# A transformer layer on eight cores: attention with one more pipeline slot, two heads per projection bank, and part of the softmax on GpSimd

### What is the reference?

```python
# x: (4, 8192, 1024); 16 heads of 64; latent 256; hidden 3072
q  = x @ Wq + bq
kv = (x @ Wdown + bdown) @ Wup + bup          # k, v per head
q, k = apply_rope(q), apply_rope(k)           # same angle for all heads of a token: cancels in the scores
att = softmax(einsum('bthd,btgd->bthg', q, k) / 8)   # over the heads g of one token
out = einsum('bthg,btgd->bthd', att, v)
x = layernorm(x + out @ Wout + bout)
h = silu(x @ w_gate.T / 127) * (x @ w_up.T / 127)
x = layernorm(x + h @ w_down.T / 127)
```

### What does the change do?

Attention gets one more slot of distance between the stages: in slot i, weighing is of chunk i-2, output projection of i-3 and transposition of i-4. The uses of the projection banks are listed anew: q and k of two heads share a bank (256 columns each), and the uses of a slot fall in two parts, one after the scores and one after the output projection. The subtraction of the maximum, the weighing by the reciprocal sum, and the root of the layer norms (a power of -0.5) are on GpSimd. ScalarE no longer loads the table set for Ln in the feed-forward part. The weights of the down projection are loaded and used in another order.

```diff
-QTR = [
-    [("lat", 0, 0), ("lat", 1, 0), ("q", 0, 0), ("q", 1, 0), ("q", 2, 0), ("q", 3, 0)],
...
+HALVES = [
+    ([("lat", 0, 0), ("lat", 1, 0)], [("q", 0, 0), ("k", 0, 0), ("k", 1, 0)]),
+    ([("q", 1, 0), ("v", 0, 0), ("v", 0, 1)], [("q", 2, 0), ("q", 3, 0)]),
+    ([("q", 4, 0), ("k", 2, 0), ("k", 3, 0)],
+     [("v", 1, 0), ("q", 5, 0), ("v", 1, 1), ("k", 4, 0), ("v", 2, 0)]),
+    ([("q", 6, 0), ("k", 5, 0), ("k", 6, 0)],
+     [("v", 2, 1), ("q", 7, 0), ("k", 7, 0), ("v", 3, 0), ("v", 3, 1)]),
 ]
...
-    return kind == "lat" or (kind == "q" and a % 4 != 3) or (kind == "k" and a % 2 == 1)
+    return kind == "lat" or (kind == "q" and a != 3) or (kind == "k" and a >= 2)
...
 # TensorE, project: two heads e of a pair a into one bank
+                        for e in range(2):
+                            for c in range(8):
+                                o = a * 1024 + c * 128 + e * 64
+                                for hf in range(2):
+                                    mm = pe.matmul(
+                                        PR[n % 3][64 * hf:64 * hf + 64, 256 * e:256 * e + 256],
+                                        wq[:, o:o + 64], x3[:, c, hf],
+                                        start=(c == 0), stop=(c == 7))
...
 # TensorE, scores(c)
-                    if c >= 2:
-                        pe.wait_ge(a_av, c - 1)
                     if c >= 3:
-                        pe.wait_ge(v_wo, 2 * (c - 2))
+                        pe.wait_ge(a_av, c - 2)
+                    if c >= 4:
+                        pe.wait_ge(v_wo, 2 * (c - 3))
...
 # TensorE, one slot
                     if i >= 0:
                         scores(i)
-                    st, n0, uses = quarter_of(i)
-                    for j, (kind, a, b) in enumerate(uses):
-                        project(n0 + j, st, kind, a, b)
-                    if i >= 1:
-                        weigh_values(i - 1)
-                    if i >= 2:
-                        project_out(i - 2)
-                    if i >= 3:
-                        turn(i - 3)
+                    first, then = halves_of(i)
+                    for u in first:
+                        project(*u)
+                    if i >= 2:
+                        weigh_values(i - 2)
+                    if i >= 3:
+                        project_out(i - 3)
+                    for u in then:
+                        project(*u)
+                    if i >= 4:
+                        turn(i - 4)
...
 # ScalarE, one slot
+                    if i >= 0:
+                        pick_even(i)
+                    for u in first:
+                        if on_act(u[2], u[3]):
+                            evict(*u)
+                    if i >= 4:
+                        normalise(i - 4)
+                    if i >= 2:
+                        collect(i - 2)
+                    if i >= 5:
+                        turned(i - 5)
+                    if i >= 0:
+                        exps(i)
+                    for u in then:
+                        if on_act(u[2], u[3]):
+                            evict(*u)
...
 # VectorE, one slot
+                    if i >= 1:
+                        sums(i - 1)
+                    if i >= 0:
+                        pick_odd(i)
+                    for u in early:
+                        evict(*u)
+                    if i >= 1:
+                        turn(i - 1, 0)
+                        turn(i - 1, 1)
+                    if i >= 3:
+                        residual(i - 3, 0)
+                    if i >= 1:
+                        turn(i - 1, 2)
+                    if i >= 3:
+                        residual(i - 3, 1)
+                    if i >= 1:
+                        turn(i - 1, 3)
+                    for u in late[:1]:
+                        evict(*u)
+                    if i >= 3:
+                        scale_of(i - 3)
+                    for u in late[1:]:
+                        evict(*u)
...
 # VectorE, eviction of a pair of heads of q or k
+                    ve.tensor_tensor(o[:, 2 * a:2 * a + 2],
+                                     PR[n % 3][:, :].rearrange("p (g n t) -> p g n t", g=2, t=2),
+                                     b2.broadcast_to([128, 2, 128, 2]), ALU.add).then_inc(v_pr, 1)
...
 # GpSimd
+                def probs(c):
...
+                    gp.tensor_tensor(Pb[:, :].rearrange("p (n g e) -> p n g e", e=2, g=16),
+                                     e4.broadcast_to([128, 16, 16, 2]),
+                                     r4.broadcast_to([128, 16, 16, 2]), ALU.mult).then_inc(g_p, 1)
+                def subtract(c):
...
+                    gp.tensor_tensor(Sm[:, :].rearrange("p (n g) -> p n g", g=16),
+                                     Sc[c % 2][:, :].rearrange("p (n g) -> p n g", g=16),
+                                     mx[:, :].unsqueeze(2).broadcast_to([128, 16, 16]),
+                                     ALU.subtract).then_inc(g_sub, 1)
+                def scale_of(c):
...
+                    gp.tensor_tensor(vep[:, :], m[:, 1:2], eps, ALU.add).then_inc(g_ve, 1)
+                    gp.wait_ge(g_ve, c + 1)
+                    gp.tensor_tensor(rstd[c % 2][:, :], vep[:, :], mhalf, ALU.pow).then_inc(g_rs, 1)
+                    gp.wait_ge(g_rs, c + 1)
+                    gp.tensor_scalar(nmb[c % 2][:, :], m[:, 0:1], rstd[c % 2][:, :], -1.0, ALU.mult,
+                                     ALU.mult).then_inc(g_st, 1)
+                for i in range(NCH):
...
+                    if i >= 1:
+                        probs(i - 1)
+                    if i >= 4:
+                        scale_of(i - 4)
+                    subtract(i)
+                    if i >= 2:
+                        add_bias(i - 2)
...
 # TensorE, down projection: order of the 24 pieces
+                KORD = list(range(9, MT)) + list(range(9))
```

More of the change, by code:

```diff
@@ L29 @@
 SCL_FF = 1.0 / (127.0 * 127.0)
-LN_SET = "natural_log_exp_and_others"
+EXP_SET = "natural_log_exp_and_others"
 SILU_SET = "silu_and_others"
-HPOS = ([16, 17, 18, 19] + [12, 13] + [8, 9, 10, 11] + [14, 15] + [20, 21, 22, 23] +
+HPOS = ([16, 17, 18, 19] + [12, 13] + [20, 21, 22, 23] + [14, 15] + [8, 9, 10, 11] +
         [0, 1, 2, 3] + [4, 5, 6, 7])
-QTR = [
[8 rows of a table removed]
+HALVES = [
[6 rows of a table added]
 ]
+QTR = [first + then for first, then in HALVES]
 USES = [u for quarter in QTR for u in quarter]
@@ L74, in v_through @@
     return (n // NU) * VBEF[NU] + VBEF[n % NU + 1]
+LAST_Q = max(n for n, u in enumerate(USES) if u[0] in "qk")
 def use_no(st, kind, a, b=0):
@@ L154, in build_nc @@
         mv = [sb(f"mv{i}", T0 + 128 + 32 * i, 2, F32) for i in range(2)]
[L155 to L158, removed]
+        rstd = [sb(f"rstd{i}", T0 + 192 + 32 * i, 1, F32) for i in range(2)]
+        nmb = [sb(f"nmb{i}", T0 + 256 + 32 * i, 1, F32) for i in range(2)]
+        vep = sb("vep", T0 + 320, 1, F32)
         bvt = sb("bvt", T0 + 384, 1024, F32)
@@ L169, in build_nc @@
         bq, bk, bdl = bias[:, 0:16], bias[:, 16:32], bias[:, 32:34]
-        par, eps = bias[:, 34:36], bias[:, 36:37]
+        par, eps, mhalf = bias[:, 34:36], bias[:, 36:37], bias[:, 37:38]
         S = E(nc.psum_tensor("S", [128, 2048], F32))
@@ L220, in quarter_of, with halves_of @@
             return st, st * NU + QBASE[i % 4], QTR[i % 4]
+        def halves_of(i):
+            st, n0, uses = quarter_of(i)
+            numbered = [(n0 + j, st) + u for j, u in enumerate(uses)]
+            k = len(HALVES[i % 4][0])
+            return numbered[:k], numbered[k:]
         with nc.Block() as blk:
@@ L243, in project @@
                     elif kind == "q":
-                        pe.wait_ge(d_wq[a // 2], 16)
+                        pe.wait_ge(d_wq[a], 16)
                         x3 = x[:, :].rearrange("p (c k f t) -> p c f k t", c=8, k=4, f=2)
[L246 to L251, removed]
+                        for e in range(2):
[6 more added lines that the diff above has]
+                                        start=(c == 0), stop=(c == 7))
                     elif kind == "k":
@@ L255, in project @@
                         l3 = lat[:, :].rearrange("p (c k f t) -> p c f k t", c=2, k=4, f=2)
[L256 to L261, removed]
+                        for e in range(2):
+                            for c in range(2):
+                                o = a * 256 + c * 128 + e * 64
+                                for hf in range(2):
+                                    mm = pe.matmul(
+                                        PR[n % 3][64 * hf:64 * hf + 64, 256 * e:256 * e + 256],
+                                        wupk[:, o:o + 64], l3[:, c, hf],
+                                        start=(c == 0), stop=(c == 1))
                     else:
@@ L368, in down @@
                         pe.wait_ge(v_r2, n - 3)
-                    for k in range(MT):
+                    for j, k in enumerate(KORD):
                         if n == 0 and k % 3 == 0:
```

(158 more changed lines are left out.)

179 lines of the change are left out of this document (68 added, 111 removed), and 7 rows, old and new, of the table QTR.

### What does the profiler show before the change?

One profiled execution on the slowest core, in us unless ns is written; L12 is line 12 of the kernel. 1 busy time (PEld: TensorE's weight loads), 2 busy tenths in 40 slices (PEclk: granted clock), 3 DMA queues, 4 the chain that ended last, 5 costly groups with the idle time before them and its releaser, 6 DMA issues.

```text
span 1620.5 us, 26709 instructions; the slowest of 8 cores (1612.6 to 1620.5 us)
## 1 busy us (share of the span) xinstructions
PE 1449.1 (89%) x9216; PEld 727.2 (45%) x9216; DVE 633.9 (39%) x1187; ACT 511.0 (32%) x963; POOL 126.7 (8%) x133
## 2 busy tenths in 40 slices
PE   5677777787787768999999999999999999999998
PEld 3444444444454333444444444444444444444443
DVE  1576676766667762222222222122222222222222
ACT  1345555555555553111121122122122122122122
POOL 2021121111112143000000000000000000000000
PEclk9888988898988779999999999999999999999999
DMA  8665657465544479711011002002002002001001
GB/s 135 128 126 130 118 124 149 101 147 98 129 105 113 100 166 166 141 40 52 1 40 65 0 34 72 0 33 72 1 31 74 1 20 85 0 14 65 1 14 65
DMA packets 112959, 119.76 MB, mean 74 GB/s; under 512 B 74688, under 2 KB 74688, under 8 KB 110656
## 3 DMA queue, kind: packets, MB, share of 16 engines
q1 hardware_dynamic: 98864, 84.99, 18.6%
q0 software_dynamic: 13968, 33.07, 13.2%
HBM read 109.14 MB, written 41.94 MB: 93 GB/s over the span
## 4 chain that ended last, share of the span: by engine, by line
PE 79%; DVE 8%; issue 5%; ACT 4%; DMA 2%; DVEq 0%; SPq 0%; POOL 0%; ACTq 0%; POOLq 0%
PE PR L357 21%; PE S L375 20%; PE PR L348 20%; PE PR L249 6%; PE S L320 5%; DVE Sc L578 2%; PE PR L259 2%; PE PR L266 2%; ACT Sc L433 2%; DMA wupv<-wupv 2%; DVE xk L627 1%; PE S L286 1%; DVE PT L620 1%; DVE mx L581 1%; PE S L304 1%
## 5 line engine op out<-in xcount | busy, mean ns | idle before, releaser
L357 PE MATMUL PR<-x1Tb,wu 128*128 128x512 bf16 x1536 | 366.2, 382 | 9.9 <-ACT sil L525 9.9
L348 PE MATMUL PR<-x1Tb,wg 128*128 128x512 bf16 x1536 | 364.4, 380 | 0.0
L694 DVE TENSOR_TENSOR h<-PR,sil 128x512 bf16<-128x512 f32 x192 | 132.7, 691 | 524.9 <-PE PR L357 513.6
L375 PE MATMUL S<-wdn,h 128*128 128x512 bf16 x1536 | 332.8, 379 | 0.0
L525 ACT ACTIVATE sil<-PR 128x512 bf16<-128x512 f32 x192 | 114.4, 597 | 562.3 <-PE PR L348 562.3
L357 PEld LDWEIGHTS PR<-x1Tb,wu 128*128 128x128 bf16 x1536 | 150.8, 98 | 193.5 <-issue 14.2
L348 PEld LDWEIGHTS PR<-x1Tb,wg 128*128 128x128 bf16 x1536 | 150.7, 98 | 181.7 <-issue 2.5
L375 PEld LDWEIGHTS S<-wdn,h 128*128 128x128 bf16 x1536 | 150.3, 98 | 181.2
L249 PE MATMUL PR<-xT,wq 128*64 128x256 bf16 x2048 | 159.9, 309 | 19.0 <-ACT Q L422 8.3
L249 PEld LDWEIGHTS PR<-xT,wq 128*64 128x64 bf16 x2048 | 123.7, 125 | 60.9 <-issue 53.5
L717 DVE SCALAR_TENSOR_TENSOR r<-S,x1k 128x512 f32<-128x512 f32 x64 | 44.2, 691 | 225.3 <-PE S L375 225.3
(11 more groups left out here) (60 smaller groups left out, 818.5 us busy)
## 6 DMA issues: line engine op xcount, KB each, us to landing
xk<-x SPq DMA_DIRECT2D x32, 512.0 KB, 4.4
y<-r SPq DMA_DIRECT2D x32, 512.0 KB, 2.7
v_s<-vtok SPq DMA_DIRECT2D x256, 32.0 KB, 3.3
V<-v_s SPq DMA_DIRECT2D x32, 256.0 KB, 3.8
x_s<-x SPq DMA_DIRECT2D x32, 256.0 KB, 5.0
x1t_s<-x1t SPq DMA_DIRECT2D x32, 256.0 KB, 5.2
x1Tb<-x1t_s SPq DMA_DIRECT2D x8, 1024.0 KB, 6.1
x1k<-x_s SPq DMA_DIRECT2D x32, 256.0 KB, 2.6
```

The lines of the kernel that those rows point to most:

```text
L348: mm = pe.matmul(PR[2 * n % 3][:, :], wg[:, m * 1024 + j * 128:m * 1024 + (j + 1) * 128], x[:, :, j, :], start=(j == 0), stop=(j == 7))
L357: mm = pe.matmul(PR[(2 * n + 1) % 3][:, :], wu[:, m * 1024 + j * 128:m * 1024 + (j + 1) * 128], x[:, :, j, :], start=(j == 0), stop=(j == 7))
L375: mm = pe.matmul(DB[n % 4], h[:, o:o + 128], wdn[:, k * 1024 + hf * 512:k * 1024 + (hf + 1) * 512], start=(k == 0), stop=(k == MT - 1))
L694: ve.tensor_tensor(h[:, o:o + 512], PR[(2 * n + 1) % 3][:, :], sil[n % 2][:, :], ALU.mult).then_inc(v_h, 1)
```

### How fast was the old version?

| | before |
|---|---|
| median of the runs | 1621.97 us (1619.92 to 1725.96) |
| the profiled execution, its own time | 1622.17 us |
| its span, slowest core | 1620.5 us |
| TensorE busy | 1449.1 us (89%) |
| VectorE busy | 633.9 us (39%) |
| ScalarE busy | 511.0 us (32%) |
| GpSimd busy | 126.7 us (8%) |
| mean granted TensorE clock, that core | 0.949 |

### What was expected?

It took TensorE to set the pace in attention, idle 4.1 us of each 17.7 us slot; 3.0 us less in each of 28 projecting slots, 84 us, takes 1622.0 us to 1538 us, range 1490 to 1585.

### Faster or slower?

Run time went down by 6.5%.

The changed kernel takes 1515.5 and 1517.9 us (1517 below) against 1622.0 us before: ratio 0.9352, 95% interval 0.9323 to 0.9382, so about 105 us less. The profiled execution took 1517.94 us, its span is 1516.3 us.

A forecast was written before the change was run, and what follows sets the result against it.

The forecast's parts named there:

- the sum of 84 us: Attention slots that project: of TensorE's 4.1 us idle a slot, 3.0 us go in each of 28, 84 us.
- the clock that the sum left out: Attention: granted clock of 0.88 against 0.99 in the dense stretch may add to the gain; no size given.
- The waits that it named: Attention: scores waiting for the residual (28.3 us), value projections for VectorE's evictions (20.2 and 16.3 us); should mostly go.
- The failed step: Attention: 3.0 us idle gone in each of 28 slots, 84 us, with the clock only a possible, unsized addition.
- the extra slot: Attention: one more slot of distance puts projections between output projection, next scores and weighing, so TensorE's waits mostly go.
- the two parts of a slot: Attention: second part of projections precedes the next scores, first part stands between scores and weighing, covering TensorE's waits.
- relief of VectorE: Attention: three longer evictions replace twelve of 0.484 us in four slots; subtraction and weighing (0.684 us) leave VectorE.
- VectorE was to lose 2.2 us a slot: Attention slots: VectorE's work falls from 12.6 us to about 10.4 us a slot, an estimate.
- GpSimd's weighing: Attention softmax: GpSimd takes 1.2 us for the weighing, 0.6 us for the subtraction, and has room.
- The last four slots: End of attention: little gain, as weight loads hold the DMA engines at 0.97 and would arrive no sooner.
- The way to slower: Attention: softmax chain crosses to GpSimd twice; slots stretched to 20 us give about 1690 us; chance of slower 0.06.

### Why was the prediction right, and where it was not?

**The outcome, 1517 us, lies within 1490 to 1585 us; the sum of 84 us was 21 us short.** The main cause is that TensorE no longer stands idle in the attention slots for banks that are freed late, and that its clock falls less often behind such gaps: in the 28 slots that project, its idle time fell by 62 us and its busy time by 48 us. Before, over the whole span, the value projections waited 52 us for VectorE to empty a projection bank, and the scores 30 us for the residual (VectorE's add, which empties the banks that the scores share); after, the value projections wait 1.3 us for VectorE and 4.2 us for ScalarE, and the scores 1.2 us for the residual. From the first score to the last the kernel took 104 us less; the start took 6 us less, and what follows the last score 7 us more.

**The idle time, and the clock that the sum left out.** The prediction took 3.0 us of idle time out of each of 28 slots, 84 us, and said that the clock might add to it. These are the 28 slots, from the first start of the scores to the 29th: before on the slowest core, after on core 7, whose span is 3 us below the slowest.

```profile
59.46:548.06 488.60, 376.20 (x3960) 234.74 (x3961) 339.65 (x685) 255.74 (x526) 82.66 (x60) 0.88 0.56 121
```

```profile
54.64:433.20 378.56, 327.74 (x3921) 215.73 (x3921) 273.76 (x533) 244.02 (x487) 147.06 (x185) 0.95 0.73 153
```

Per slot, TensorE's idle time went from 4.0 to 1.8 us, 2.2 us less where 3.0 was predicted: 62 us in all, not 84. The waits that it named went nearly whole, from 82 to 7 us, but new ones came before the weighing of the values: 26 us for the scores' eviction (12 us before) and 25 us for V read back from memory (none before).

TensorE's busy time, for nearly the same matmuls, went from 13.4 to 11.7 us a slot: 48 us in all, none of it in the sum. Most of that goes with the granted clock: weighted by TensorE's busy time it rose from 0.87 to 0.96 in these slots, which makes 38 of the 48 us. (From 130 to 410 us alone the eight cores show 0.88 to 0.92 before and 0.97 to 0.99 after.) Before, a gap of 3.3 us idle was followed by 6.8 us at the lower of the two levels, 1.2 GHz. The failed step is thus a size, in two terms: the idle time was put too high, and the clock, named as a possible addition, was left at nothing though with the rest of the busy time it was more than two fifths of the gain. That the total was missed by only 21 us is partly luck, since the two errors ran against each other. The Trainium skill's page TensorE: Matmul & The Clock Gate, section A second HAM failure mode: psum-queue depth-cycling, tells of such a kernel, in which small idle times between the groups in PSUM banks make the clock swing between its levels; the trace before agrees in that its clock swings, 0.88 in the mean. When the gap of about 1 us before the scores alone was filled with 43 us of repeated transpositions, the kernel before took 1627 us, and the cores' clocks, 0.88 to 0.92 before, came only to 0.90 to 0.93, while the longer waits at the values stayed.

**Which part of the change does it.** The prediction gave the credit to the extra slot and to the two parts of a slot, and let relief of VectorE help. The waits went as it said, but the credit was wrong in part. Put back one at a time in the changed kernel, the two parts cost nothing that can be told (1514 to 1530 us), one head per bank nothing (1513 us), the order with the choice of evicting engines less than nothing (1505 us), the softmax on GpSimd 10 us (1527 us). Only the distance is missed by much: with the old distance the kernel took 1563 us, 46 us more, as VectorE then waits in mid-slot for the exponential (24 us) and for the weighing on GpSimd (26 us) of the same chunk and evicts the values behind that. Yet the extra distance without pairs, parts, order and GpSimd made the kernel slower than before, 1644 us, with 106 us of waits at the value projections, and so did the order with its engines alone, 1667 us; both together gave 1583 us, in one run.

So the gain is joint. The distance takes ScalarE's wait for the subtraction, 62 us before, out of the slots (one wait of 11.5 us is left); that pairs, parts, order and GpSimd each help the projections to endure what lateness is left, and cover for one another, fits the times but was not taken apart. Two things stay open: how the last 66 us, from 1583 to 1517 us, divide among pairs, parts and GpSimd, and what the distance is worth by itself. All runs with the extra slot, and the one with the old distance too, have the changed kernel's programs on VectorE and ScalarE, in which evictions stand in blocks and not between the steps of the softmax as before, and no run separates the two.

**VectorE and GpSimd.** VectorE was to lose 2.2 us a slot and lost 2.3 us, from 12.1 to 9.8 us over the 28 slots; GpSimd's weighing was put at 1.2 us and took 1.04 us, the subtraction at 0.6 us and took 0.62 us. These sizes were right and mattered little: VectorE was busy only 12.1 of 17.5 us a slot before, and what held TensorE was the work that VectorE's program had in front of the evictions.

**The last four slots.** "Little" was right, its reason was not: the weight loads did come sooner. They start when the last projections are done, so they moved forward with the slots: the DMA engines were full until about 677 us before and until about 565 us after. The feed-forward part gained nothing by it. The last slots even took a little longer, 39.1 us from the 29th score to the last where it was 35.6 us, and from the last score to the end it is 1043 us after and 1036 us before.

**The way to slower**, a slot stretched to 20 us by the crossings to GpSimd, did not come: no wait of TensorE for GpSimd is listed in the slots. It was real in kind: where the old distance was kept, VectorE stood 26 us for GpSimd's weighing.

### What carries over to other kernels?

When TensorE waits for a bank, read in the timeline what stands before the eviction in the evicting engine's program, its own work as well as its waits for other engines; busy totals don't show it. Parts that mend the same wait hide one another when they are taken away one at a time, and can each be harmful alone: build the two-by-two table before crediting any, and see that the edit called one part carries no other with it. When a sum takes out idle time of some microseconds, look at the clock level behind the gaps and give it a term of its own.

### What did the runs show of the hardware?

- A gap of 3.3 us in TensorE's work was followed by 6.8 us at half clock. Not every such gap was: on core 3 of the changed kernel 3.2 us idle, up to 336.4 us, was followed by full clock (1.00 from 336.4 to 430 us). Filling two thirds of the time in the 29 waits of about 1 us at the scores raised the mean clock of the eight cores by 0.025, by 0.00 to 0.05 on a core.
- GpSimd took 1.04 us for the weighing that took VectorE 0.68 us, and 0.62 us for the subtraction that took 0.43 us: 1.5 times as long. The Trainium skill's page GPSIMD Engine Reference, section 4.1 Engine selection, says about twice for operations with two inputs; the measurement decides here. Moving both back to VectorE still made the kernel 10 us slower.
- With most slots at 11.5 to 13.8 us, reading V back from memory became a wait of TensorE (21.3 us in 130 to 640 us) that the slots of 16.5 to 19.7 us had hidden. With the values projected first in equally short slots it was 0 to 5 us.
